# A fused attention and expert kernel: the first two tiles' last context rows loaded in float32, the loads, first products and clearing of the start reordered

**Profiler page.** How to read it: one execution, slowest core, us unless ns; L and a number is a source line. 1 busy time by engine, 2 the same in 40 slices (tenths; PEclk the granted TensorE clock), 3 DMA queues, 4 the chain that set the end, 5 groups by cost and what they waited for, 6 DMA issues and landing times.

```text
span 469.6 us, 18886 instructions
## 1 busy us (share of the span) xinstructions
PE 435.0 (93%) x7202; PEld 339.9 (72%) x7202; DVE 353.0 (75%) x1457; ACT 227.2 (48%) x645; POOL 235.9 (50%) x433
## 2 busy tenths in 40 slices
PE   6999999999999999998698878787699999999996
PEld 6988999988888888885354556554377677777675
DVE  6877777776667766666555668875699999999994
ACT  1123444444455444553667868876344444444442
POOL 5756666665655556644535355664233433333331
PEclk8899999999999999997759989999799999999999
DMA  5786333355434678342236553300000000000000
GB/s 157 236 226 184 97 94 95 95 140 157 141 105 123 165 217 246 102 121 62 91 118 174 144 147 107 92 5 3 1 13 17 19 17 14 17 18 17 19 19 23
DMA packets 50409, 45.09 MB, mean 96 GB/s; under 512 B 3792, under 2 KB 42384, under 8 KB 50192
## 3 DMA queue, kind: packets, MB, share of 16 engines
q1 hardware_dynamic: 49920, 43.79, 32.4%
q10 hardware_dynamic: 400, 0.10, 0.1%
HBM read 31.19 MB, written 10.58 MB: 89 GB/s over the span
## 4 chain that ended last, share of the span: by engine, by line
PE 84%; ACT 6%; issue 5%; DVE 3%; POOL 1%; DMA 0%; ACTq 0%; DVEq 0%; POOLq 0%
PE psum L1059 8%; PE psum L862 7%; PE psum L863 6%; PE psum L932 6%; PE psum L1048 6%; PE psum L1049 6%; PE psum L963 4%; PE psum L1037 3%; PE psum L1045 3%; PE psum L928 3%; PE psum L943 3%; PE psum L912 3%; PE psum L1019 3%; PE psum L984 2%; PE psum L1003 2%
## 5 line engine op out<-in xcount | busy, mean ns | idle before, releaser
L478 POOL TENSOR_TENSOR arena<-arena,half 128x1 f32<-128x1 f32 x32 | 17.5, 548 | 83.6 <-DVE arena L826 83.6
L459 POOL TENSOR_TENSOR arena<-arena 128x512 f32<-128x512 f32 x32 | 33.5, 1047 | 43.6 <-DVE arena L764 43.6
L862 PE MATMUL psum<-arena 128*128 128x129 f32 x256 | 53.1, 289 | 0.0
L720 DVE SCALAR_TENSOR_TENSOR arena<-row_sb,arena,psum 128x128 f32<-128x128 f32 x128 | 36.6, 377 | 17.5 <-PE psum L932 17.4
L863 PE MATMUL psum<-arena 128*128 128x129 f32 x256 | 49.5, 274 | 0.0
L501 ACT ACTIVATE pos_st<-psum 128x512 f32<-128x512 f32 x32 | 19.1, 597 | 54.3 <-PE psum L963 54.2
L425 POOL TENSOR_TENSOR arena<-arena,half 128x1 f32<-128x1 f32 x32 | 17.5, 548 | 51.9 <-DVE arena L679 51.9
L1059 PE MATMUL psum<-w_sb,arena 128*128 128x128 f32 x320 | 41.1, 275 | 1.7 <-ACT arena L579 1.7
L862 PEld LDWEIGHTS psum<-arena 128*128 128x128 f32 x256 | 40.4, 198 | 1.0 <-DMA arena<-piece_scratch 0.2
L1059 PEld LDWEIGHTS psum<-w_sb,arena 128*128 128x128 f32 x320 | 38.4, 192 | 2.8 <-ACT arena L579 2.2
L863 PEld LDWEIGHTS psum<-arena 128*128 128x128 f32 x256 | 38.9, 192 | 0.0
(11 more groups left out here) (149 smaller groups left out, 1244.7 us busy)
## 6 DMA issues: line engine op xcount, KB each, us to landing
arena<-in_ctx_main SPq DMA_DIRECT2D x32, 512.0 KB
pos_scratch<-pos_st SPq DMA_DIRECT2D x32, 256.0 KB, 3.2
pos_sb<-pos_scratch SPq DMA_DIRECT2D x64, 128.0 KB, 2.9
k_blk<-k_all SPq DMA_DIRECT2D x64, 32.0 KB
out_x<-x_all SPq DMA_DIRECT2D x32, 64.0 KB, 1.5
pos_sb<-in_mask SPq DMA_DIRECT2D x1, 1028.0 KB, 5.1
arena<-piece_scratch SPq DMA_DIRECT2D x64, 9.1 KB
w_sb<-in_weights SPq DMA_DIRECT2D x1, 964.0 KB, 7.1
```

Source lines behind the costliest of these rows:

```text
L459: pool.tensor_tensor(z_sb[:, slot, :].rearrange("p (h j) -> p h j", h=HEADS), sc[:, slot, :].rearrange("p (h j) -> p h j", h=HEADS), mx[:, ...
L720: dve.scalar_tensor_tensor(t_sb[:, slot, b, :], ROW("xbv"), g_sb[:, slot, b, D:GW], t_bank[:, b * D:(b + 1) * D], ALU.mult, ALU.add).then_ ...
L862: mm(o, c_sb[:, slot, b, 0, 0:D], c_sb[:, slot, b, 0, :], start=True, stop=False)
```

**Old kernel.**

| | us |
|---|---|
| median of 3 runs | 468.46 (467.53 to 471.03) |
| the profiled execution's own time | 471.76 |
| its span in the trace | 469.6 |
| TensorE busy | 435.0 (93%) |
| VectorE busy | 353.0 (75%) |
| GpSimd busy | 235.9 (50%) |
| ScalarE busy | 227.2 (48%) |

**Computes.**

```python
def _L0_xattn_ref(q, k, v, mask, ...):          # q = layernorm(x), k = v = ctx (128, 257, 128)
    Q, K, V = (_split_heads(_linear(...)) ...)   # 16 heads of 8
    score = jnp.einsum('bhqd,bhkd->bhqk', Q, K) / dk
    attn = jnp.where(mask, -jnp.inf, score)      # no softmax
    ctx = jnp.einsum('bhqk,bhkd->bhqd', attn, V)
    return layernorm(q + _linear(ctx, wo_w, wo_b)) * ln_g + ln_b
# second: 16-head self attention over 32 tokens with relative positions and softmax
# third: gated expert block, top 2 of 8 routed experts and 2 shared ones
x = x + _L0_xattn_ref(_layernorm(x), ctx_1024, ctx_1024, mask, ...)
x = x + _L0_attn_ref(_layernorm(x), ...)
x = x + _L0_ffn_ref(_layernorm(x), ...)
```

**Patch.** Row 257 of tiles 0 and 1 (eight batches) is loaded in float32 as single rows on one partition, `cl_row`, which lies in the storage of `v_blk`; tiles 2 and on keep the pieces. SyncE issues the context of tile 0 second, right after the last rows, then the part of the weights that the first steps read (842 of the 1,749 early columns), the rows, the context of tile 1, the mask, the other weights and more x. The first two tiles of x (before: four) and the direct rows go through ScalarE's queue. TensorE runs tile 0's Gram products before it waits for weights; the warming products on zeros go from 14 and 16 to 9 and 3; the position keys are made at the end of step 1. The key blocks are cleared by ScalarE, one block of 128x1024 in each of the steps 1 to 12. The mask's reduction is in four parts and moves to VectorE's step 3, and the position keys' spread to step 4.

```diff
+FIRST_COLS = WEIGHT_AT["xwo"][0]
+EARLY_X, MORE_X = 2, 8
+ROW_TILES = 2
...
+        cl_row = v_blk[0:1].rearrange(...)[:, 0:ROW_TILES * BT * GW].rearrange("p (b n) -> p b n", n=GW)
...
             sp.dma_start(cl_all[:], ctx_last).then_inc(last_in, 16)
-            sp.dma_start(x_all[:, 0:EARLY_X, :], x_tok[:, 0:EARLY_X, :]).then_inc(x_in, 16)
-            sp.dma_start(w_sb[:, 0:EARLY_COLS], weights[:, 0:EARLY_COLS]).then_inc(weights_in, 16)
+            load_main(0, 0)
+            sp.dma_start(w_sb[:, 0:FIRST_COLS], weights[:, 0:FIRST_COLS]).then_inc(weights_in, 16)
+            sp.dma_start(row_sb[:], rows.partition_broadcast(P)).then_inc(rows_in, 16)
+            load_main(1, 1)
+            sp.dma_start(mask_sb[:].bitcast(mybir.dt.uint8), mask).then_inc(mask_in, 16)
+            sp.dma_start(w_sb[:, FIRST_COLS:EARLY_COLS], weights[:, FIRST_COLS:EARLY_COLS]).then_inc(more_weights_in, 16)
+            sp.dma_start(x_all[:, EARLY_X:MORE_X, :], x_tok[:, EARLY_X:MORE_X, :]).then_inc(more_x_in, 16)
+            sp.wait_ge(last_zeros_set, 2)
+            sp.wait_ge(pieces_stored, 16)
...
-            pool.memset(k_blk[:, 0], 0.0).then_inc(zeros_set, 1)
+            pool.memset(clw[:], 0.0).then_inc(last_zeros_set, 1)
+            pool.memset(clm[:], 0.0).then_inc(last_zeros_set, 1)
...
-                for g in range(1, KB):
-                    if is_step(i, g):
-                        pool.memset(k_blk[:, g], 0.0).then_inc(zeros_set, 1)
...
+            act.dma_start(x_all[:, 0:EARLY_X, :], x_tok[:, 0:EARLY_X, :]).then_inc(x_in, 16)
+            act.dma_start(cl_row[:, :, 0:D], ctx_last[0:ROW_TILES * BT, :].unsqueeze(0)).then_inc(last_row_in, 16)
...
+                if on(1) and i <= KB * HG:
+                    g, h = (i - 1) // HG, (i - 1) % HG
+                    act.activation(k_blk[:, g, h, :].rearrange("p (k n) -> p k n", k=KT), calm[:].unsqueeze(1).broadcast_to([P, KT, P]), ACT.Copy).then_inc(keys_cleared, 1)
...
-            keep_warm(6, 14)
-            pe.wait_ge(weights_in, 16)
+            keep_warm(6, 9)
             ident = W("ident")
-            mm(bank[7][:, 0:POS], W("awp"), W("pe"), start=True, stop=True).then_inc(pos_keys, 1)
-            pe.wait_ge(bk_set, 1)
...
+                        if j < ROW_TILES:
+                            r = BT * j + b
+                            last = mm(o, cl_row[:, r, 0:D], cl_row[:, r, :], start=False, stop=True)
+                        else:
+                            last = mm(o, clw[:, slot, b, 0:D], clm[:, slot, b, :], start=False, stop=True)
...
                 if on(0):
+                    if is_step(j, 0):
+                        pe.wait_ge(ones_set, 2)
+                        pe.wait_ge(last_row_in, 16)
+                        pe.wait_ge(ctx_in[slot], loads_in(j, slot, 1))
+                        gram(0)
+                        gram(1)
+                        pe.wait_ge(weights_in, 16)
                     pe.wait_ge(x1_done, j + 1)
...
                     if is_step(j, 0):
-                        keep_warm(6, 16)
-                    pe.wait_ge(ctx_in[slot], loads_in(j, slot, 3))
-                    gram(0)
+                        keep_warm(6, 3)
+                    else:
+                        pe.wait_ge(ctx_in[slot], loads_in(j, slot, 1))
+                        if j >= ROW_TILES:
+                            pe.wait_ge(last_rows_in[slot], 32 * (j // 2))
+                        gram(0)
...
+                if is_step(j, 1):
+                    pe.wait_ge(more_weights_in, 16)
+                    mm(bank[7][:, 0:POS], W("awp"), W("pe"), start=True, stop=True).then_inc(pos_keys, 1)
```

More of the change, by code:

```diff
@@ L40 @@
 WEIGHT_BLOCKS = [
-    ("xwq", D), ("xwk", D), ("xwv", D), ("xwo", D),
-    ("awq", D), ("awk", D), ("awv", D), ("awp", D), ("awo", D),
+    ("ident", P), ("xwq", D), ("xwk", D), ("xwv", D), ("blk128", P), ("blk32", 32),
     ("xbq", 1), ("xbk", 1), ("xbv", 1), ("abq", 1), ("abk", 1), ("abv", 1), ("u", 1), ("v", 1), ("gamma", 1), ("beta", 1),
-    ("pe", POS), ("ident", P), ("blk32", 32), ("blk128", P), ("head8", 8), ("ones4", 4),
-    ("batch_row", P), ("batch_tile", TILES), ("lower", EXPERTS * EXPERTS),
+    ("batch_row", P), ("batch_tile", TILES),
+    ("xwo", D), ("awq", D), ("awk", D), ("awv", D), ("awp", D), ("awo", D),
+    ("pe", POS), ("head8", 8), ("ones4", 4), ("lower", EXPERTS * EXPERTS),
     ("w1", FR), ("w3", FR), ("shared", SW), ("w2", FF),
@@ L61 @@
 EARLY_COLS = WEIGHT_AT["w1"][0]
-EARLY_X, MORE_X = 4, 8
+FIRST_COLS = WEIGHT_AT["xwo"][0]
+EARLY_X, MORE_X = 2, 8
+ROW_TILES = 2
+MASK_PARTS = 4
+MASK_COLS = S * S2 // 4 // MASK_PARTS
 def perceiver_kernel(nc, x, ctx_main, ctx_last, mask, weights, rows, out, pos_scratch, piece_scratch):
@@ L111, in perceiver_kernel @@
         mask_sb = pos_sb[:].rearrange("p a t n -> p (a t n)")[:, 0:S * S2 // 4]
+        flag_part = sb("flag_part", [P, MASK_PARTS])
         cl_piece = sb("cl_piece", [P, PIECES, GW], bf16)
@@ L116, in perceiver_kernel @@
         v_blk = sb("v_blk", [P, 2, BT, HG, OW])
+        cl_row = v_blk[0:1].rearrange("p s b g o -> p (s b g o)")[:, 0:ROW_TILES * BT * GW].rearrange("p (b n) -> p b n", n=GW)
         arena = sb("arena", [P, ARENA])
@@ L214, in perceiver_kernel @@
         o_ps_t, a_ps_t, cnt_ps_t = ymc_bank[:, 0:HG * OW], xnt_ps_t, xt_ps_t
-        weights_in, rows_in, late_weights_in = sem("weights_in"), sem("rows_in"), sem("late_weights_in")
+        weights_in, more_weights_in, rows_in, late_weights_in = (
+            sem("weights_in"), sem("more_weights_in"), sem("rows_in"), sem("late_weights_in"))
+        last_row_in, keys_cleared, values_cleared, part_set = sem("last_row_in"), sem("keys_cleared"), sem("values_cleared"), sem("part_set")
         x_in, more_x_in, late_x_in, mask_in = sem("x_in"), sem("more_x_in"), sem("late_x_in"), sem("mask_in")
-        ctx_in = [sem("ctx_in0"), sem("ctx_in1")]
-        half_set, ones_set, last_ones_set, zeros_set = sem("half_set"), sem("ones_set"), sem("last_ones_set"), sem("zeros_set")
+        ctx_in, last_rows_in = [sem("ctx_in0"), sem("ctx_in1")], [sem("last_rows_in0"), sem("last_rows_in1")]
+        half_set, ones_set, last_ones_set, last_zeros_set = sem("half_set"), sem("ones_set"), sem("last_ones_set"), sem("last_zeros_set")
         calm_set = sem("calm_set")
@@ L319, in _, with load_main @@
         def _(sp):
+            def load_main(i, slot):
+                sp.dma_start(c_sb[:, slot, :, :, 0:D], ctx_main[bass.ds(i, 1)].rearrange("o p b c d -> (o p) b c d")).then_inc(ctx_in[slot], 16)
             sp.dma_start(cl_all[:], ctx_last).then_inc(last_in, 16)
-            sp.dma_start(x_all[:, 0:EARLY_X, :], x_tok[:, 0:EARLY_X, :]).then_inc(x_in, 16)
-            sp.dma_start(w_sb[:, 0:EARLY_COLS], weights[:, 0:EARLY_COLS]).then_inc(weights_in, 16)
-            def load_context(i, slot, on):
[L325 to L333, removed]
-                    pieces = piece_scratch[:, bass.ds(i * BT, BT), :].rearrange("k b n -> k (b n)")
[L336 to L341, removed]
@@ new lines, in _ @@
+            sp.wait_ge(last_zeros_set, 2)
+            sp.wait_ge(pieces_stored, 16)
+            def load_context(i, slot, on):
+                if on(0) and i >= ROW_TILES:
+                    sp.wait_ge(g_ps, 2 * i - 2)
+                    load_main(i, slot)
+                    pieces = piece_scratch[:, bass.ds(i * BT, BT), :].rearrange("k b n -> k (b n)")
+                    sp.dma_start(clw[0:NP2, slot], pieces.unsqueeze(1).broadcast_to([PIECES, PIECES, BT * GW])).then_inc(last_rows_in[slot], 16)
+                    sp.dma_start(clm[0:NP2, slot], pieces.unsqueeze(0).broadcast_to([PIECES, PIECES, BT * GW])).then_inc(last_rows_in[slot], 16)
@@ L352, in load_context @@
                                 sp.wait_ge(k_done, KT * g + KT)
-                                sp.wait_ge(zeros_set, g + 1)
+                                sp.wait_ge(keys_cleared, HG * (g + 1))
                             load_keys(g, n)
@@ L387, in load_positions @@
                     sp.dma_start(pos_sb[S * b:S * b + S, u % UPG], pos_scratch[g, :, b, k:k + UT, :]).then_inc(pos_in[u % UPG], 16)
-            sp.wait_ge(ones_set, 3)
             pipeline(sp, load_context, POS_AT + 3)
@@ L405, in _ @@
             pool.memset(half[:], -0.5).then_inc(half_set, 1)
-            pool.memset(clw[:], 0.0).then_inc(ones_set, 1)
-            pool.memset(clm[:], 0.0).then_inc(ones_set, 1)
             pool.memset(c_sb[:, :, :, :, D:GW], 1.0).then_inc(ones_set, 1)
+            pool.memset(cl_row[:, :, D:GW], 1.0).then_inc(ones_set, 1)
             pool.memset(cl_piece[:, 0:1, D:GW], 1.0).then_inc(last_ones_set, 1)
             pool.memset(cl_piece[:, 1:PIECES, D:GW], 0.0).then_inc(last_ones_set, 1)
-            pool.memset(k_blk[:, 0], 0.0).then_inc(zeros_set, 1)
+            pool.memset(clw[:], 0.0).then_inc(last_zeros_set, 1)
+            pool.memset(clm[:], 0.0).then_inc(last_zeros_set, 1)
             pool.wait_ge(half_set, 1)
@@ L441, in cross @@
```

(44 more changed lines are left out.)

**After the run.** New time over old: 1.0116, so slower.

The kernel became slower: 476.19 us as the median of four runs (472.65 to 478.99), beside 469.12 us for the kernel before in the same comparison. The ratio is 1.0116, with a 95% interval from 1.0073 to 1.0159; it is not the quotient of the two medians, which is 1.0151. The forecast was 461 us. The trace is of an execution of 478.03 us, one of the two long ones of the four (the others took 472.65, 474.36 and 478.99).

A forecast was written before the change was run, and what follows sets the result against it. The prediction took TensorE to bound the kernel from its first Gram product on. An earlier start saved 8 us, less 0.5 us for the mask's reduction and clock: 468.46 - 7.5, about 461 us, range 457.5 to 465.5.

The forecast's parts named there:

- From tile 2 on TensorE bounds the kernel: Settled steps: TensorE is busy 12.00 of 12 us, so an earlier pipeline start comes off the end almost whole.
- The mask's reduction and fewer warming products: Reduction of about 2.5 us before a product of step 2, and possible loss of TensorE's clock: 0.5 us off the gain.
- The rival in which TensorE waits at a low clock through steps 1 and 2: Large first loads delay pieces and x, ScalarE's clears hold up later steps; all gain lost, 470 us; slower given 0.03.
- Tile 0's products at 5 us, the key-bias product at 9 to 10: Pipeline start: Gram products at about 5 us, transpose at 7, key-bias product at 9 to 10, some 10 us earlier.
- Tile 2's context is the last thing to arrive: Start of step 2: context, queued behind about 3.9 MB, in at 17 to 18 us against about 25.7; 8 us saved.
- VectorE's first cast is short: Kernel start: the cast, 3.84 us beside GpSimd's clear of 3.51 us, becomes short once that clear is gone.
- ScalarE's clears fit into its idle time: Twelve clears of about 1.1 us each fit the 1.84 us ScalarE idles before each step's first copy.

**Why the prediction was wrong.**

**The main cause.** TensorE worked through tiles 0 and 1 at its lower level, from tile 0's first product at 6.84 us to about 33.3 us, with 0.43 us for a pair of float32 passes that takes 0.22 us afterwards. With 14 instead of 9 first warming products, and nothing else changed, the kernel took 467.43 us instead of 476.19. With the single rows of context (row 257 of tiles 0 and 1) spread over 128 partitions with zeros, and nothing else changed, it took 468.29 us. None of the ten executions of either was longer than 470.05 us, none of the four with neither edit shorter than 472.65. The ratios to the kernel before go from 1.0116 (1.0073 to 1.0159) to 0.9935 (0.9892 to 0.9978) and 0.9932 (0.9897 to 0.9967), so either edit is worth some 1.8%, or 8.5 us. In the traces tile 2's transpose moves from 32.19 us to 22.52 and 23.13.

**How the level was lost.** Two parts of the change are needed for it, since taking back either one restores the time. The nine warming products end at 5.2 us with the level still low (18 passes in 4.21 us, 0.23 us each). In five kernels with 14 such products the level came up among them, at moments from about 4 to about 6 us, and in one only at their end, at 7 us; whether nine would always miss it is not known. Then come the products with one row: TensorE is busy for all but a little, 7.46 of the 7.50 us from 6.8 to 14.3, yet the level does not rise, while the same number of products with 128 rows raised it at about 13 us. Once the level is up, single-row products do not bring it down: in the kernel before with those products alone the pitch of a pair stayed 0.22 us. The Trainium skill, page "TensorE: Matmul & The Clock Gate", section "What's actually happening", says that "the default state is throttled, and activity releases the throttle"; the traces agree in that every one of them begins at the lower level, with 0.23 us for a warming pass. The 26 us that TensorE spent at it here, almost without a gap, are of this kernel with its single rows alone. Whether the 127 rows that are left out matter, or the 0.23 us by which the weight loads ahead of and behind each single-row product come late, was not separated. Nor was the second lot of warming products, cut from 16 to 3, put back alone.

**The steps of the forecast, one by one.**

- *From tile 2 on TensorE bounds the kernel, so a shift of the start is carried to the end whole.* Right in the main: 443.9 us from tile 2's transpose to the end before, 443.8 after, so it carried a loss of 6.5 us as well. That the two agree to 0.1 us is luck, as in the traces of the six other kernels this stretch takes from 439.9 to 445.0 us.
- *The mask's reduction and fewer warming products, which may cost some clock; 0.5 us taken off for both.* This is the step that failed: the clock alone cost about 8.5 us. The warming products of the kernel before ran at 0.50 of the clock and ended with the level raised at 15.5 to 16 us, just as tile 0 began. They had been read as filling for a wait, and what they bought was not priced.
- *The rival in which TensorE waits at a low clock through steps 1 and 2, which ends at 470 us.* The low clock was right, and so was the late x. But TensorE did not wait: it was busy, and at the lower level from tile 0 on. The size was too small, 476.19 us, and so was the chance given to slower, 3%.
- *Tile 0's products at 5 us, the key-bias product at 9 to 10.* Missed: 6.84 and 16.98 us. With both edits in one kernel, 14 warming products and the rows over 128 partitions, the key-bias product comes at 12.2 us, so 2 to 3 us of the miss belong to later landings and the steps between, and the rest to the level and the single rows.
- *The change of product, from bfloat16 pieces to a single float32 row, was not priced at all.* At the upper level a batch with a single-row float32 product starts 1.06 us behind the last instead of 0.55; the kernel before with these products alone took 473.35 us, ratio 1.0072 (1.0030 to 1.0114), which is 3.4 us.
- *Tile 2's context is the last thing to arrive, at 17 to 18 us, 8 us saved.* Also missed, though the landing was about right: its load was issued at 14.93 us in the kernel after, and the DMA engines' busy share fell to 0.41 from 18 to 19 us and 0.02 in the next microsecond. Tile 2 was waiting for something else. With the level restored it starts at 22.5 to 23.2 us, about 3 us sooner than in the kernel before. In those traces VectorE held it: in the kernel with both edits it waited 5.6 us for x, whose load stood behind the mask, and then reduced the mask for 2.5 us before it masked tile 1's product. With x loaded ahead of tile 1's context and the mask as well, tile 2's transpose came at 20.26 us, and with three quarters of the reduction left out as well at 19.53. The times of these kernels, 467.08 and 465.32 us, do not settle what this is worth (ratios to the kernel before of 0.9922 and 0.9893, 0.9968 with both edits alone, with intervals that overlap).
- *VectorE's first cast is short without GpSimd's clear beside it.* Right: 0.23 us instead of 3.84. In the kernel with both edits GpSimd first clears the spread rows, so that its fills run until 3.92 us, and there the same cast took 1.06 us, from 2.95 to 4.01.
- *ScalarE's clears fit into its idle time.* Right: 1.06 us each, and it still idles 0.90 us before the next step's first copy, where it was 1.84 us.

No repair reached the forecast of 461 us. The kernel that comes nearest, with both edits, x loaded ahead and three quarters of the reduction left out, has a median of 465.32; one of its four executions took 461.55 us, and it would be luck to count that one.

**What to carry to other kernels.**

Warming products set the speed of what follows them: before they are cut, ask at which level the first real products will then run, and price the whole stretch at half speed. Read TensorE's level from the duration of one fixed product early and late, not from its busy share. A start that is pulled forward is worth only as much as the slowest of its suppliers allows: follow VectorE's order and the queue to the first settled step. Price a product with few rows from a measured one, not by its arithmetic.

**What the runs showed of the hardware.**

- The granted clock can read 1.00 while TensorE works at half speed: 1.00 from 6.8 to 33.2 us in the kernel after, with pairs of 0.43 us. In the kernel with x loaded ahead it reads 0.66 over 21 to 24 us, where such pairs stand too. The Trainium skill, "TensorE: Matmul & The Clock Gate", section "Seeing it yourself", warns that the trace's clock events have been "observed to be unreliable"; this case agrees.
- The level can fall behind a short lull. With both edits TensorE was busy 1.47 of the 3 us from 18 to 21 us, and the granted clock read 0.51 and 0.50 over the next six; a pair of float32 passes then takes 0.43 us again. What this costs in the kernel's time is not settled: it took 469.03 us, with an interval that overlaps those of either edit alone.
- A float32 product of one row costs more than one of 128: the weight loads for it and behind it each start 0.23 us late at the lower level, and the pitch of a batch at the upper one is 1.06 us, where with 128 rows it is 0.67 us (7.75 to 8.42 us in the kernel with both edits).
- A small store takes long among large loads: the pieces, 97 KB, took 10.5 us to land in the kernel after, issued at 4.35 us while SyncE's loads were under way, and SyncE, which waits for them, issued tile 2's context only at 14.93 us. In the kernel before it was issued at 7.7 us, when the DMA engines were idle, and took 3.1 us. That the loads are the cause is argued from these two cases.
